# Four-piece final sum over routed results, three of the pieces taken before the last expert tiles, with the tile order and the tile tables changed to match

**Profile.** The page is one execution under the profiler, slowest core; times in us unless marked ns, Lnnn a source line. Parts: engine busy times, 40 slices in busy tenths (PEclk is TensorE's granted clock), DMA queues, the critical chain, the costliest instruction groups (busy, mean ns, idle before and its releaser), DMA issues.

```text
span 490.8 us, 11726 instructions
## 1 busy us (share of the span) xinstructions
PE 443.7 (90%) x3799; PEld 439.1 (89%) x3800; DVE 333.9 (68%) x1027; ACT 304.3 (62%) x596; POOL 239.7 (49%) x433
## 2 busy tenths in 40 slices
PE   3978999999999999999999999978799999999900
PEld 3967999999999999999999999978799999999900
DVE  1987768787878678787787789665676454554316
ACT  2234975874874884875865863267967777777600
POOL 3115612335354265365266256366578876667620
PEclk9999999999999999999999999989999999999955
DMA  5999899998799886896896840112245233232159
GB/s 196 398 339 321 291 268 386 373 321 276 214 336 351 269 251 226 260 270 215 263 283 206 265 164 23 39 56 56 66 129 135 81 90 80 71 86 73 39 183 351
DMA packets 60614, 101.83 MB, mean 208 GB/s; under 512 B 5296, under 2 KB 19248, under 8 KB 60560
## 3 DMA queue, kind: packets, MB, share of 16 engines
q1 hardware_dynamic: 55664, 91.22, 57.5%
q0 software_dynamic: 4896, 9.94, 6.7%
HBM read 87.67 MB, written 13.47 MB: 206 GB/s over the span
## 4 chain that ended last, share of the span: by engine, by line
PE 80%; DMA 7%; DVE 5%; issue 3%; ACT 2%; SPq 1%; DVEq 1%; POOL 1%; ACTq 0%; POOLq 0%
PE psum L1116 45%; PE psum L1209 12%; PE psum L1198 9%; PE psum L1100 5%; DMA adj_ring<-in_adj 3%; PE psum L1062 2%; DMA adj_ring<-results 2%; PE psum L1186 1%; PE psum L1074 1%; PE psum L1131 1%; PE psum L1151 1%; DMA b_left_right<-in_L_gnn_b_right 1%; ACT hidden_T L659 1%; DVE p_buf L947 1%; PE psum L1125 1%
## 5 line engine op out<-in xcount | busy, mean ns | idle before, releaser
L1116 PE MATMUL psum<-x_norm_aug,p_buf 128*128 128x129 f32 x2048 | 249.5, 278 | 4.1 <-DVE p_buf L947 2.1
L1116 PEld LDWEIGHTS psum<-x_norm_aug,p_buf 128*128 128x128 f32 x2048 | 239.4, 194 | 5.3 <-DVE p_buf L947 2.9
L947 DVE SCALAR_TENSOR_TENSOR p_buf<-beta_row,right_weight,psum 128x512 f32<-128x512 f32 x256 | 186.3, 744 | 43.1 <-PE psum L1116 31.2
L539 ACT ACTIVATE mask_ring<-adj_ring 128x1024 uint8<-128x1024 f32 x124 | 122.6, 1045 | 14.0 <-DMA adj_ring<-in_adj 14.0
L523 POOL DMA_INDIRECT results<-y_out,tile_dest x78 | 77.1, 989 | 21.1 <-issue 18.1
L1209 PE MATMUL psum<-wide,hidden_T 128*128 x624 | 76.5, 276 | 5.6 <-ACT hidden_T L659 5.4
L1209 PEld LDWEIGHTS psum<-wide,hidden_T 128*128 128x128 f32 x624 | 72.8, 191 | 6.7 <-issue 6.7
L439 POOL DMA_INDIRECT routed_rows<-payload,slot x64 | 63.7, 996 | 18.9 <-issue 18.9
L659 ACT ACTIVATE hidden_T<-psum,b_columns 128x256 f32<-128x256 f32 x156 | 61.3, 477 | 13.7 <-PE psum L1198 12.9
L1198 PE MATMUL psum<-tile_T_high,w_of_tile 128*128 128x256 f32 x312 | 66.0, 294 | 0.0
L428 POOL TENSOR_TENSOR held_pool<-held_pool 128x1 f32<-128x1 f32 x47 | 12.8, 273 | 81.0 <-DVE slot L832 63.5
(11 more groups left out here) (183 smaller groups left out, 440.9 us busy)
## 6 DMA issues: line engine op xcount, KB each, us to landing
adj_ring<-in_adj SPq DMA_DIRECT2D x64, 1024.0 KB, 7.9
tile_rows<-routed_rows SPq DMA_DIRECT2D x39, 130.0 KB
wide<-in_L_gnn_context SPq DMA_DIRECT2D x8, 512.0 KB, 8.7
adj_ring<-results SPq DMA_DIRECT2D x8, 512.0 KB, 7.1
x_rows<-in_x SPq DMA_DIRECT2D x4, 512.0 KB, 14.4
wide<-in_L_ffn_W SPq DMA_DIRECT2D x1, 2048.0 KB, 15.1
out<-adj_ring SPq DMA_DIRECT2D x4, 512.0 KB, 4.9
results<-y_out,tile_dest POOLq DMA_INDIRECT x78
```

Source lines behind the costliest of these rows:

```text
L539: last = nc.scalar.activation(mring[:, n % RING, at], ring[:, n % RING, at], ACT.Sign)
L947: nc.vector.scalar_tensor_tensor(pbuf[:, b % DEEP], beta_row[:, g % 2], wv[:, b:b + 1], turned_mask(b), ALU.max, ALU.mult).then_inc(masked, 1)
L1116: last = nc.tensor.matmul(at, pbuf[:, b % DEEP, i * P:(i + 1) * P], xh[:, b], start=(b == 0 and i % 2 == 0), stop=(b == NB - 1), skip_grou ...
```

**Old kernel.**

- median of 3 runs: 493.75 us (493.69 to 494.04)
- the profiled execution's own time: 492.54 us
- its span in the trace: 490.8 us
- TensorE busy: 443.7 us (90%)
- VectorE busy: 333.9 us (68%)
- granted TensorE clock, mean: 0.969
- bytes moved by DMA: 101.83 MB, mean 208 GB/s

**Reference program.**

```python
x = x + gnn(layernorm(x), context, adj, ...)            # 4096 x 128
# experts: E = 8, H = 512, top 2 of 8 for each token
weights = top_p / top_p.sum(-1)
h = gelu(einsum('end,edh->enh', xn * ln_g + ln_b, W1) + b1)
y = einsum('enh,ehd->end', h, W2) + b2
x = x + (weights[:, :, None] * sel(y, top_idx)).sum(axis=1)
```

**Patch.** Results rows of a token are complete once both of its expert tiles are scattered. The late part of the tile table now has two parts: first the tiles that hold the rest of the rows known after 6 groups (the counts rounded up to whole tiles, so that with the first 16 they are at most 32), then all others. Bounds, starts and skips of these 16 stretches are computed with broadcast multiplies by a triangle of ones and reductions in place of chains of one-column additions. The early table is computed by one or two VectorE instructions at each of 18 of the last group's 32 blocks, each waiting for those before it, and is filled at block 28, before at block 15.

At the end, the sync engine waits for 32 tiles, issues the loads of the first three quarters (3072 tokens) behind the last tile's row load, and waits for the rest of the tiles. The last quarter is loaded, added and stored in two halves. VectorE adds the first quarter between its steps for tiles 36, 37 and 38, the second ahead of the last tile's bias addition, the others behind it. The first three quarters are loaded into space that the tiles do not use (that of x_norm_aug and mask_ring), the last, as before, into that of adj_ring. The diff, without declarations:

```diff
 EARLY = 16
+OPENED = 32
+LATE = 2 * E
...
+        QT = T // 4
+        flat_xh = xh_all[:].rearrange("p t d -> p (t d)")
+        flat_masks = mring[:].rearrange("p a b c -> p (a b c)").bitcast(FP32)
+        flat_ring = ring[:].rearrange("p a b c -> p (a b c)")
+        res = [flat[:, n * 2 * QT * D:(n + 1) * 2 * QT * D].rearrange("p (k t d) -> p k t d", k=2, t=QT)
+               for flat, n in ((flat_xh, 0), (flat_xh, 1), (flat_masks, 0), (flat_ring, 0))]

...
+        PIECES = ((0, 0, QT), (1, 0, QT), (2, 0, QT), (3, 0, QT // 2), (3, QT // 2, QT))
+        res_ld, summed, stored = [sem(f"results_loaded{k}") for k in range(len(PIECES))], sem("summed"), sem("stored")
...
+                for serve in before.get(UNROLL * LAST + q, ()):
+                    serve()
...
+            def piece_in(n):
+                k, t0, t1 = PIECES[n]
+                for o in range(2):
+                    sp.dma_start(res[k][:, o, t0:t1],
+                                 results[o * N:(o + 1) * N].rearrange("(p t) d -> p t d", p=P)[:, QT * k + t0:QT * k + t1]).then_inc(res_ld[n], 16)
+
+            def piece_out(n):
+                k, t0, t1 = PIECES[n]
+                sp.wait_ge(summed, n + 1)
+                sp.dma_start(out_v[:, (QT * k + t0) // IT:(QT * k + t1) // IT], by_group(res[k][:, 0, t0:t1])).then_inc(stored, 16)
+
+
+            for q in range(UNROLL):
+                sp.wait_ge(sent[q], 32 * (OPENED // UNROLL))
+            for n in range(3):
+                piece_in(n)
+            piece_out(0)
             for q in range(UNROLL):
                 sp.wait_ge(sent[q], 32 * ((NT - q + UNROLL - 1) // UNROLL))
-            for k in range(4):
-                for o in range(2):
-                    sp.dma_start(res[:, o, 8 * k:8 * k + 8],
-                                 results[o * N:(o + 1) * N].rearrange("(p t) d -> p t d", p=P)[:, 8 * k:8 * k + 8]).then_inc(res_ld[k], 16)
-            for k in range(4):
-                sp.wait_ge(summed, k + 1)
-                sp.dma_start(out_v[:, 8 * k // IT:(8 * k + 8) // IT], by_group(res[:, 0, 8 * k:8 * k + 8])).then_inc(stored, 16)
-            sp.wait_ge(stored, 16 * 4)
+            for n in range(3, len(PIECES)):
+                piece_in(n)
+            for n in range(1, len(PIECES)):
+                piece_out(n)
+            sp.wait_ge(stored, 16 * len(PIECES))
...
+            own(nc.gpsimd.memset(upto[:], 1.0))
+            nc.gpsimd.affine_select(out=upto[:], in_=upto[:], compare_op=ALU.is_ge, fill=0.0, base=0,
+                                    pattern=[[1, LATE], [-1, LATE]], channel_multiplier=0).then_inc(consts, 1)
...
+            def count_rows():
+                own.wait()
+                own.mark(nc.vector.tensor_tensor(rows_of[:], carry[:], region0[:], ALU.subtract))
+
             def count_tiles(over):
-
-                own(nc.vector.tensor_tensor(ntile[:, 0], carry[:], region0[:], ALU.subtract))
-                own(nc.vector.tensor_scalar(ntile_i[:, 0], ntile[:, 0], float(over), None, ALU.add))
-                own(nc.vector.tensor_scalar(ntile_i[:, 1], ntile_i[:, 0], TR.bit_length() - 1, None, ALU.logical_shift_right))
-                own(nc.vector.tensor_copy(ntile[:, 1], ntile_i[:, 1]))
-
-            def first_sums_of_tiles():
-
-                own.mark(nc.vector.tensor_scalar(ntile[:, 2], ntile[:, 1], -float(TR), float(REGION), ALU.mult, ALU.add))
-                own(nc.vector.tensor_copy(ntile[:, 3, 0:1], ntile[:, 1, 0:1]))
-                sum_tiles(1, E // 2)
-
-            def sum_tiles(e0, e1):
-                for e in range(e0, e1):
-                    own(nc.vector.tensor_tensor(ntile[:, 3, e:e + 1], ntile[:, 3, e - 1:e], ntile[:, 1, e:e + 1], ALU.add))
-
-            def compare_tiles(n):
-
-                shape = [P, E, n]
-                own(nc.vector.tensor_tensor(cmp[:, 0, :, 0:n], kk[:, 0:n].unsqueeze(1).broadcast_to(shape),
-                                            ntile[:, 3].unsqueeze(2).broadcast_to(shape), ALU.is_ge))
-                own(nc.vector.tensor_tensor(cmp[:, 1, :, 0:n], cmp[:, 0, :, 0:n], ntile[:, 2].unsqueeze(2).broadcast_to(shape), ALU.mult))
+                own.wait()
+                own.mark(nc.vector.tensor_scalar(tiles_i[:, 0], rows_of[:], float(over), None, ALU.add))
+
+            def shift_tiles():
+                own.wait()
+                own.mark(nc.vector.tensor_scalar(tiles_i[:, 1], tiles_i[:, 0], TR.bit_length() - 1, None, ALU.logical_shift_right))
+
+            def tiles_to(to):
+                own.wait()
+                own.mark(nc.vector.tensor_copy(to, tiles_i[:, 1]))
+
+            def up_to(each, n):
+                own.wait()
+                own.mark(nc.vector.tensor_tensor(sums_upto[:, 0:n, 0:n], each.unsqueeze(1).broadcast_to([P, n, n]), upto[:, 0:n, 0:n], ALU.mult))
+
+            def sum_up_to(to, n):
+                own.wait()
+                own.mark(nc.vector.tensor_reduce(to, sums_upto[:, 0:n, 0:n], AX_X, ALU.add))
+
+            def skip_of_early():
+                own.wait()
+                own.mark(nc.vector.tensor_scalar(full[:, 2], full[:, 0], -float(TR), float(REGION), ALU.mult, ALU.add))
+
+            def early_left():
+                own.wait()
+                own.mark(nc.vector.tensor_tensor(taken[:, 0], full[:, 0], full[:, 1], ALU.subtract))
+
+            def early_left_too():
+                own.wait()
+                own.mark(nc.vector.tensor_scalar(taken[:, 1], taken[:, 0], float(EARLY), None, ALU.add))
+
+            def take_early():
+                own.wait()
+                own.mark(nc.vector.scalar_tensor_tensor(bounds[:, 0:E], taken[:, 1], 0.0, full[:, 0], ALU.max, ALU.min))
+
+            def cmp_of(k, m, n):
+                return cmp[:, k, 0:m * n].rearrange("p (e n) -> p e n", e=m)
+
+            def compare_tiles(ends, m, n):
+                own.wait()
+                own.mark(nc.vector.tensor_tensor(cmp_of(0, m, n), kk[:, 0:n].unsqueeze(1).broadcast_to([P, m, n]),
+                                                 ends.unsqueeze(2).broadcast_to([P, m, n]), ALU.is_ge))
+
+            def compare_skips(skips, m, n):
+                own.wait()
+                own.mark(nc.vector.tensor_tensor(cmp_of(1, m, n), cmp_of(0, m, n), skips.unsqueeze(2).broadcast_to([P, m, n]), ALU.mult))
+
+            def sum_compared(m, n):
+                own.wait()
                 for k in range(2):
-                    own.mark(nc.vector.tensor_reduce(tab[:, k, 0:n], cmp[:, k, :, 0:n].rearrange("p e n -> p n e"), AX_X, ALU.add))
-
-            def fill_table(k0, n):
-
+                    own.mark(nc.vector.tensor_reduce(tab[:, k, 0:n], cmp_of(k, m, n).rearrange("p e n -> p n e"), AX_X, ALU.add))
+
+            def fill_table(k0, n, expert):
                 own.wait()
                 own.mark(nc.vector.scalar_tensor_tensor(tab[:, 2, 0:n], kk[:, 0:n], float(TR), tab[:, 1, 0:n], ALU.mult, ALU.add))
-                own(nc.vector.tensor_scalar(table[:, 0, k0:k0 + n], tab[:, 0, 0:n], float(E - 1), None, ALU.min))
-
-            def take_early():
-
-                own(nc.vector.tensor_tensor(taken[:, 1, 0:E], ntile[:, 3], ntile[:, 1], ALU.subtract))
-                own(nc.vector.tensor_scalar(taken[:, 2, 0:E], taken[:, 1, 0:E], -1.0, float(EARLY), ALU.mult, ALU.add))
-                own.mark(nc.vector.memset(taken[:, 0, E:E + 1], 0.0))
-                own(nc.vector.scalar_tensor_tensor(taken[:, 0, 0:E], taken[:, 2, 0:E], 0.0, ntile[:, 1], ALU.max, ALU.min))
+                own.mark(nc.vector.tensor_scalar(table[:, 0, k0:k0 + n], tab[:, expert, 0:n], float(E - 1), None, ALU.min))

             def fill_early():
-                fill_table(0, EARLY)
+                own.wait()
                 nc.vector.tensor_copy(table[:, 1, 0:EARLY], tab[:, 2, 0:EARLY]).then_inc(table_ok, 1)


-            early_table = {4: lambda: count_tiles(0), 10: first_sums_of_tiles, 11: lambda: sum_tiles(E // 2, E), 13: take_early,
-                           14: lambda: compare_tiles(EARLY), 15: fill_early}
+            early_table = {1: count_rows, 2: lambda: count_tiles(0), 3: shift_tiles, 5: lambda: tiles_to(full[:, 0]),
+                           6: lambda: count_tiles(TR - 1), 7: shift_tiles, 8: lambda: tiles_to(bounds[:, E:2 * E]),
+                           9: lambda: up_to(full[:, 0], E), 10: lambda: sum_up_to(full[:, 1], E), 11: skip_of_early,
+                           14: early_left, 15: early_left_too, 16: take_early, 17: lambda: compare_tiles(full[:, 1], E, EARLY),
+                           18: lambda: compare_skips(full[:, 2], E, EARLY), 21: lambda: sum_compared(E, EARLY),
+                           24: lambda: fill_table(0, EARLY, 0), 28: fill_early}
...
+                count_rows()
                 count_tiles(TR - 1)
-                own(nc.vector.tensor_tensor(ntile[:, 1], ntile[:, 1], taken[:, 0, 0:E], ALU.subtract))
-                own(nc.vector.tensor_tensor(taken[:, 1, 0:E], taken[:, 0, 1:E + 1], taken[:, 0, 0:E], ALU.subtract))
```

(81 more changed lines are left out.)

**After the run.** New time over old: 0.9849, so faster.

The changed kernel takes 486.31 us in the median of 4 runs (485.22 to 488.92), the kernel before 493.89 us in 4 runs beside it: a ratio of 0.9849, with a 95% interval of 0.9813 to 0.9885. It is 7.6 us faster, where 10 were forecast.

A forecast was written before the change was run, and what follows sets the result against it. TensorE was taken to bound the kernel up to the end of the last tile, with nothing overlapping behind it. The terms summed as 493.75 - 9.8 + 0.4 - 0.5 = 483.8 us, range 481.8 to 486.5.

The forecast's parts named there:

- this part: Tail behind the last scatter: 3 MB of loads and one store move under the last tiles, removing about 9.8 us.
- Its own terms: Behind the last landing: 2 us issuing, 3 to 4 loading, 1.3 additions, 3.3 last store, put at 9.5 to 10 us.
- The term of 0.4 us: Before the last bias addition: the second quarter's additions (2.5 us) cost 0.4 us, as GpSimd still scatters the tile before.
- The early table in small steps: Early tile table: small steps win back part of TensorE's 2.1 us wait for p_buf, say 0.5 us.
- The rival: Last tiles: early loads delay scatters and VectorE in step 37, TensorE stalls, gain lost, 495 us; chance of slower 0.02.

**Why the prediction was right about the gain and too high in its size.**

**Main cause of the outcome: the final loads, with one store and a part of the additions, now run under the last tiles.** From the last scatter's landing to the end of the span the profile before shows 19.5 us, the changed kernel 10.3 us, and 10.0 us in a second profile of it. With the new tables and tile order kept, but all loads waiting for all tiles again, the kernel took 492.81 us, 1.0002 (0.9977 to 1.0027) of the kernel before, while the whole change gives 0.9849. The prediction took this part at 9.8 us, with 9.5 to 10 us left behind the landing; measured were a gain of 9.2 to 9.5 us and a rest of 10.0 to 10.3 us. That step held, within 0.3 to 0.6 us. Its own terms, 2 us of issuing, 3 to 4 of loading, 1.3 of additions and 3.3 for the last store, add up to 9.6 to 10.6 us and not to 9.5 to 10, and the measured rest lies inside them: in the changed kernel's first profile the last half landed 6.0 us after the last scatter, its additions took 1.4 us and the rest of the span 2.8 us.

**The step that failed: what VectorE's additions do ahead of the landing.** The prediction charged 0.4 us because two additions stand before the last bias addition, and argued that GpSimd is still scattering the tile before. The bias addition is indeed late and costs next to nothing, under 0.1 us. But the additions slow the scatters themselves: of the last four two took 1.91 and 1.14 us instead of 0.97 to 0.99, and the small GpSimd operation ahead of a tile's scatters 0.37 to 0.45 instead of 0.2 us. From the bias addition of the last tile but one to the last landing 7.77 us became 9.27 us. With the additions of the second and third quarters held back until all scatters had landed the stretch was 7.76 us; with the first quarter's store held back instead it stayed at 9.28 us; with reductions of one SBUF input and the same length in place of the additions, which delay the last bias addition as much, it was 7.82 us. The term of 0.4 us should have been 1.5 us, by another mechanism.

The changed kernel's first profile also shows when it happens (start us, us, engine, line, operation):

```profile
462.65 0.98 POOL L562 DMA_INDIRECT results<-y_out,tile_dest  x1 [0.15 <-POOL held_pool L467]
462.70 1.21 DVE L1121 TENSOR_TENSOR x_norm_aug<-x_norm_aug 128x1024 f32<-128x1024 f32 x1
...
469.14 1.22 DVE L1126 TENSOR_TENSOR x_norm_aug<-x_norm_aug,x_rows 128x1024 f32<-128x1024 f32 x1
469.31 1.91 POOL L562 DMA_INDIRECT results<-y_out,tile_dest  x1 [0.15 <-POOL held_pool L467]
```

A scatter that began 0.05 us before an addition took its usual 0.98 us; one that began 0.17 us into an addition of 1.22 us took 1.91 us, what was left of the addition and then 0.86 us more. The Trainium skill, "SBUF — State Buffer", section "Who interferes with whom", says that a VectorE instruction with two SBUF inputs contends with a GpSimd instruction that reads SBUF, and that the one that comes second waits for the first to finish. Two things agree with it: the 1.91 us inside an addition, and the 0.98 us of a scatter that began inside a reduction of one input. The other order does not: the addition behind the scatter that came first took its usual 1.21 us and did not wait for the scatter to end. The same section infers that building the descriptors of a DMA is not held up by such an addition. These scatters also take their row numbers from SBUF and are held up, as the 1.91 us show; whether the reading or the building is what waits, no run here tells. Nor are additions of two inputs alone in this: a scatter that began 0.08 us into a copy of weights, an instruction of 0.43 us with one SBUF input, took 1.19 us in the kernel before.

**The early table in small steps** was put at 0.5 us, as a part of the 2.1 us that TensorE waited for p_buf. Only one of these waits, 0.6 us, lies in the last group, where the early table is made, and it is gone: the changed kernel's profiles show none between 284 and 318 us. The whole stretch gained more. From TensorE's first multiplication by p_buf for the last group to the turning of the first tile 34.6 us passed in the kernel before (284.21 to 318.84), and 33.6 us in both profiles of the changed kernel (288.33 to 321.92 and 284.90 to 318.49) and with the new tables and tile order alone (284.71 to 318.31). The early table is what the change alters there, so it gave 1.0 us, twice the term. In whole times it cannot be told: with the tables and the order alone the ratio was 1.0002, give or take 0.25%.

**The rival did not happen.** It had the early loads delay the scatters and stall VectorE in step 37, and TensorE with it. From 445 to 466 us TensorE was busy for all of 21.0 us while DMA moved 209 GB/s where it had moved 52, and the scatters next to the loads took 0.97 to 0.99 us.

**The rest stands in no term, and its cause is open.** The forecast was 483.8 us and the measurement 486.31 us, inside the range of 481.8 to 486.5 by 0.2 us. Of the 2.5 us, 1.1 us are the scatters (1.5 less the 0.4 charged) and 0.3 to 0.6 us the longer rest behind the landing, while the early table gave 0.5 us more than its term. That leaves 1.3 to 1.6 us. A second set of the changed kernel took 485.16 us against 493.1 us of the kernel before, a gain of 7.9 us in place of 7.6. Executions of one and the same kernel differ by as much in their early part: in the changed kernel's first profile TensorE waited 3.8 us near 70 us for ScalarE, which waited for an adjacency load, against 2.4 us in the second, and had 3.4 us at 1.2 GHz behind it; the first tile began at 321.9 against 318.5 us. Why that load lands later in some executions was not found. A low granted clock from 13 to 40 us is not the reason: both profiles had 0.56 there. Nor is it settled that the change has no part in it: each of the six profiles with the new tables has this wait, of 2.2 to 3.8 us, and the one profile of the kernel before has none.

**What to carry to other kernels.**

Moving loads of finished results under the last compute steps is worth nearly the whole of their time if their buffers are free: here 3 of 4 MB, 9.2 us of the tail. Before placing work on an engine with idle time, look at what runs beside it on the other engines and at where its inputs lie: VectorE additions of two SBUF inputs beside GpSimd's scatters gave 1.5 us back, and the same additions put behind the scatters, where VectorE only waited for the last quarter, cost at most 0.3 us. A stretch between two fixed events within the tail shows such a microsecond where the medians of whole runs, spread over 2 to 3 us, do not.

**What the runs showed of the hardware that was not expected.**

A GpSimd scatter of 128 rows that starts while VectorE adds two SBUF tiles of 128x1024 waits for the rest of that addition and then takes about 0.85 us more: 1.91 us with 1.06 us of the addition left, 1.14 us with 0.30 us left, instead of 0.97 to 0.99. Inside a copy of weights with one SBUF input (128x512, 0.43 us) it took 1.19 us with 0.35 us left; inside a reduction with one SBUF input 0.98 us with 0.78 us left. An addition that starts behind a scatter keeps its 1.21 us, and so does the scatter its 0.98 us.

A granted clock of 0.56 from 13 to 40 us had little effect on when the first tile was turned: 318.5 us in the changed kernel's second profile, against 318.3 us with the new tables and tile order alone, where the clock was 1.00 in that stretch. In both TensorE then waited near 70 us behind an adjacency load, 2.4 and 2.2 us.
